# Six of the first group's eight row stores are issued by GpSimd, in pieces of 4 and 8 rows

## What was changed

Of the first group's stores, those with `q` 0 to 5 leave SyncE's queue. GpSimd waits until the first group's 12 units are copied and then issues them as 28 transfers: two sets of three stores, each set in the 14 pieces of `PIECES`, an entry of which names the store in the set, its rows, and its columns. Stores 6 and 7 stay with SyncE, and so do all stores of later groups. A piece's columns are the whole row, the first column alone, or all but the first. The pieces signal a semaphore of their own. The counts that the copiers and SyncE wait for on the old one are lower by 6 transfers.

```diff
+EASED = [[0, 1, 2], [3, 4, 5]]
+PIECES = [(0, slice(0, 4), slice(0, None)), (0, slice(4, 8), slice(0, 1)), (0, slice(8, 16), slice(0, None)),
+          (0, slice(4, 8), slice(1, None)), (1, slice(0, 4), slice(0, 1)), (1, slice(0, 4), slice(1, None)),
+          (1, slice(4, 8), slice(0, None)), (1, slice(8, 12), slice(0, None)), (1, slice(12, 16), slice(0, 1)),
+          (1, slice(12, 16), slice(1, None)), (2, slice(0, 8), slice(0, None)), (2, slice(8, 12), slice(0, 1)),
+          (2, slice(12, 16), slice(0, None)), (2, slice(8, 12), slice(1, None))]
+EASED_STORES = len(EASED) * len(EASED[0])
...
-            eng.wait_ge(stored[1], FOURS * 16)
+            eng.wait_ge(stored[1], (FOURS - EASED_STORES) * 16)
+            eng.wait_ge(eased_stored, len(EASED) * len(PIECES) * 16)
             copy_group(eng, copy, own, FIRST_UNITS + UNITS_PER_GROUP, 1)
...
+        def rows_out(first, tiles, q):
+            size = ROWS * WINDOWS[q] * tiles
+            to = out[bass.ds(first * TILE_SIZE + ROWS * sum(WINDOWS[:q]) * tiles, size)]
+            return to.rearrange("(p c) -> p c", p=ROWS)
+
+        def windows(tiles, buffer, q, rows=slice(0, ROWS), cols=slice(0, None)):
+            begin = SHARED * q + 1
+            end = begin + (WINDOWS[q] if cols.stop is None else cols.stop)
+            return packed[q + rows.start * FOURS:q + (rows.stop - 1) * FOURS + 1:FOURS, buffer,
+                          (begin + cols.start) * tiles:end * tiles]
...
                         if group == 0:
-                            store(0, FIRST_TILES, 1, q)
+                            if q not in sum(EASED, []):
+                                store(0, FIRST_TILES, 1, q)
...
+        @block.gpsimd
+        def _(pool):
+            wait_copied(pool, FIRST_UNITS)
+            for stores in EASED:
+                for n, rows, cols in PIECES:
+                    q = stores[n]
+                    to = rows_out(0, FIRST_TILES, q)[rows, cols.start * FIRST_TILES:(cols.stop or WINDOWS[q]) * FIRST_TILES]
+                    pool.dma_start(to, windows(FIRST_TILES, 1, q, rows, cols)).then_inc(eased_stored, 16)
```

More of the change, by code:

```diff
@@ L86, in pairwise_dots_kernel @@
         stored = [sem(f"stored{b}") for b in range(PACKS)]
+        eased_stored = sem("eased_stored")
         whole_stored = [sem(f"whole_stored{n}") for n in range(WHOLE_UNITS)]
@@ L152, in copy_all @@
                 copy_group(eng, copy, own, turn * GROUP_TURN + FIRST_UNITS, 0)
-                eng.wait_ge(stored[1], turn * FOURS * 16 + FOURS * 16)
+                eng.wait_ge(stored[1], turn * FOURS * 16 + (FOURS - EASED_STORES) * 16)
                 copy_group(eng, copy, own, turn * GROUP_TURN + FIRST_UNITS + UNITS_PER_GROUP, 1)
@@ L156, in copy_all @@
             copy_group(eng, copy, own, LAST_START - UNITS_PER_GROUP, 0)
-            eng.wait_ge(stored[1], (GROUP_TURNS + 1) * FOURS * 16)
+            eng.wait_ge(stored[1], ((GROUP_TURNS + 1) * FOURS - EASED_STORES) * 16)
             for n in range(LAST_UNITS):
@@ L195, in store @@
             def store(first, tiles, buffer, q):
[L196 to L199, removed]
+                sp.dma_start(rows_out(first, tiles, q), windows(tiles, buffer, q)).then_inc(stored[buffer], 16)
             for u in range(SINGLES):
@@ L233, in _ @@
                 store(LAST_START * TILES_PER_UNIT, LAST_TILES, 1, q)
-            sp.wait_ge(stored[1], (GROUP_TURNS + 2) * FOURS * 16)
+            sp.wait_ge(stored[1], ((GROUP_TURNS + 2) * FOURS - EASED_STORES) * 16)
+            sp.wait_ge(eased_stored, len(EASED) * len(PIECES) * 16)
             sp.wait_ge(stored[0], (GROUP_TURNS + 1) * FOURS * 16)
```

## The computation

```python
dot = jnp.einsum('bnd,bmd->bnm', x, x)        # x: (16384, 32, 128) f32
iu, ju = jnp.triu_indices(32, k=1)
return dot[:, iu, ju]                         # (16384, 496)
```

## The kernel as it stood

| | before |
|---|---|
| time, median of 3 runs | 720.05 us |
| the profiled execution's own time | 720.72 us |
| its span in the trace | 718.9 us |
| TensorE, matmul busy | 539.5 us (75%) |
| VectorE busy | 482.9 us (67%) |
| ScalarE busy | 405.5 us (56%) |
| GpSimd busy | 0.2 us (0%) |
| moved by DMA | 304.81 MB, 424 GB/s over the span |
| granted TensorE clock, mean | 0.926 |

### Profiler output for the unedited kernel

The page is one execution under the profiler, slowest core; times in us unless marked ns, Lnnn a source line. Parts: engine busy times, 40 slices in busy tenths (PEclk is TensorE's granted clock), DMA queues, the critical chain, the costliest instruction groups (busy, mean ns, idle before and its releaser), DMA issues.

```text
span 718.9 us, 36087 instructions
## 1 busy us (share of the span) xinstructions
PE 539.5 (75%) x16384; PEld 530.4 (74%) x16384; DVE 482.9 (67%) x1016; ACT 405.5 (56%) x1017; POOL 0.2 (0%) x4
## 2 busy tenths in 40 slices
PE   5677977787787786777877676977776778778775
PEld 5667977787777786777877676977776678778775
DVE  3456986586666685675775766766857657668665
ACT  3346865565555564564665655655646546557554
POOL 0000000000000000000000000000000000000000
PEclk9799999999999999998999999999999999989998
DMA  9999999999999999999999999999999999999996
GB/s 381 423 426 422 428 434 426 435 429 430 433 427 431 429 431 433 432 429 431 432 428 433 432 430 433 431 429 429 433 428 434 431 431 431 432 432 429 430 427 235
DMA packets 17394, 304.81 MB, mean 424 GB/s; under 512 B 3424, under 2 KB 3424, under 8 KB 4064
## 3 DMA queue, kind: packets, MB, share of 16 engines
q1 hardware_dynamic: 16800, 303.54, 98.9%
q10 hardware_dynamic: 576, 1.05, 0.4%
HBM read 268.44 MB, written 36.14 MB: 424 GB/s over the span
## 4 chain that ended last, share of the span: by engine, by line
DMA 70%; PE 26%; issue 2%; SPq 0%; ACT 0%; DVEq 0%; DVE 0%
DMA x<-later_x 70%; PE gram L101 26%; SPq L187 0%; DVEq L68 0%; DVE whole L128 0%; ACT packed L128 0%; ACT packed L130 0%
## 5 line engine op out<-in xcount | busy, mean ns | idle before, releaser
L101 PE MATMUL gram<-x 128*64 128x64 f32 x16384 | 539.5, 232 | 171.8 <-DMA x<-later_x 151.0
L101 PEld LDWEIGHTS gram<-x 128*64 128x64 f32 x16384 | 530.4, 148 | 180.7 <-issue 123.5
L128 DVE COPY packed<-gram 32x512 f32<-32x512 f32 x504 | 343.3, 681 | 228.4 <-PE gram L101 174.4
L128 ACT COPY packed<-gram 32x512 f32<-32x512 f32 x504 | 290.8, 577 | 303.8 <-PE gram L101 249.4
L130 DVE COPY packed<-gram 32x192 f32<-32x192 f32 x504 | 170.1, 338 | 0.0
L130 ACT COPY packed<-gram 32x192 f32<-32x192 f32 x504 | 154.7, 307 | 0.0
L128 DVE COPY whole<-gram 32x512 f32<-32x512 f32 x8 | 5.4, 681 | 1.4 <-PE gram L101 1.3
L128 ACT COPY whole<-gram 32x512 f32<-32x512 f32 x8 | 4.6, 578 | 2.4 <-PE gram L101 2.4
L128 ACT ACT_TABLE_LOAD x1 | 1.3, 1283 | 0.8 <-PEq L246 0.8
L246 POOL MEMSET const-uint8-127<- 128x1 uint8 x1 | 0.1, 102 | 0.0
L246 POOL MEMSET const-bfloat16-1.0<- 128x1 bf16 x1 | 0.1, 101 | 0.0
## 6 DMA issues: line engine op xcount, KB each, us to landing
x<-later_x SPq DMA_DIRECT2D x83, 3072.0 KB, 26.3
dots<-packed SPq DMA_DIRECT2D x52, 342.0 KB, 24.0
dots<-packed SPq DMA_DIRECT2D x52, 270.0 KB, 26.8
x<-first_x SPq DMA_DIRECT2D x4, 1024.0 KB, 7.9
x<-later_x SPq DMA_DIRECT2D x3, 1024.0 KB, 23.4
whole_dots<-whole ACTq DMA_DIRECT2D x4, 256.0 KB, 7.4
dots<-packed SPq DMA_DIRECT2D x4, 228.0 KB, 14.2
dots<-packed SPq DMA_DIRECT2D x4, 180.0 KB, 14.7
```

The costliest lines, as they stand in the source:

```text
L101: last = nc.tensor.matmul(own, x[:, b, cols], x[:, b, cols], start=True, stop=True)
L128: done = copy(to[:, 0:FOURS, :, :], dots)
```

## Timing with the edit

New time over old: 1.0037, so close to no change.

The kernel became slower: 722.71 us (median of 6 runs, 722.48 to 723.03) against 719.98 us (6 runs, 719.57 to 720.49) beside it on the same chip. The ratio is 1.0037, with a 95% interval of 1.0026 to 1.0047, or 2.7 us. The profiled execution after took 722.48 us, with a span of 720.7 us.

A forecast was written before the change was run, and what follows sets the result against it. DMA engines bound the kernel, the slowest setting the end. If the four relieved engines lag, the end comes 1 to 2.5 us earlier, 718.6 us; if all are equal, 0.9 plus about 0.6 later, 721.5. Range 716.8 to 721.8 us.

The forecast's parts named there:

- What bounds the kernel: Whole kernel: DMA engines busy in every slice at 431 GB/s, about 27 GB/s each; the engine furthest behind sets the end.
- a piece of four rows takes four engines: GpSimd's pieces: 32 portions of four rows go round the engines eight times; one-column pieces all fall on the same four.
- four engines would be relieved of 2.8 us of work: First group's six stores: four engines move 75 KB or 2.8 us less, the other twelve 25 KB or 0.9 us more.
- The likeliest case: End of the kernel: the four relieved engines lag by 2 us or more; end 1 to 2.5 us earlier, 718.6 us.
- every piece starts at the same engine: GpSimd's pieces: four engines get ten rows per set, not three, 190 KB or 7 us more; 727 us; any slowdown 0.25.
- The extra transfers: GpSimd's queue: 22 more transfers, small packets of 80 ns per engine, at most 1.8 us each, probably a third.
- the stores' order costs little: First group's stores: the ring lasts through a few us, and 59.6 to 91 us hangs on TensorE anyway; no size given.

## Review

### Why the prediction was wrong

The prediction was 718.6 us, 716.8 to 721.8; the kernel took 722.71 us.

**What bounds the kernel: right.** The forecast said that the DMA engines bound it and that the slowest engine, not the sum, sets the end. From 198 to 660 us the kernel moves 431 GB/s before and after; what differs is the tail, where the DMA share from 700 to 710 us falls from 0.87 to 0.61.

**The step that failed: that a piece of four rows takes four engines "and the next piece the next four".** On that rested the sum by which four engines would be relieved of 2.8 us of work and the other twelve get 0.9 us more. The runs show the reverse: after the pieces, four engines land the next loads 6 to 7 us behind the rest, and the twelve are 1.3 to 2.0 us earlier than before. With four of the stores issued in pieces of four whole rows, which by taking turns would have been even, four engines lag again (a load landed on them at 118.4 to 119.3 us, on the twelve by 111.3 us), and the kernel took 722.96 us. The pieces of four rows therefore always go to the same four engines. The Trainium skill, in "DMA: Bandwidth & Descriptors", section "Why a DMA increments its semaphore by 16 and not by 1", says that GpSimd's transfers of fewer than 16 shares take consecutive engines from a cursor that goes round; this is the rule that the forecast used, and this case's trace does not agree with it. The same section has an exception: some direct copies from GpSimd get 16 shares all the same, a sixteenth of the partitions each, rounded up, so that 100 partitions put data on engines 0 to 14. Taken to four rows, that is one row on each of the same four engines, and with this the trace agrees, though it does not number them. The likeliest case also needed the four relieved engines to be those that lag: before, one engine alone is last at the last 3 MB load, by 3.4 us.

**The main cause of the 2.7 us is this uneven share.** By the diff, if all pieces start at one engine, four engines move ten rows of each set of three stores, four move two, and eight none, where each moved three. The landings show the four lagging engines, but not the other two groups: the twelve are earlier by about the same time. The lag is not made up later: of the four engines, two are 6.6 and 6.7 us behind the eighth of the sixteen landings at 112 us, and 6.5 and 6.7 us at the last 3 MB load, 580 us later; the other two are 9.8 and 10.4 us behind by then. That load landed at 702.2 us instead of 699.6, the last TensorE stretch, 11.43 us in both, started that much later, and the last store landed at 720.2 us instead of 718.5. With the same six stores in 28 slices of columns, all 16 rows each, that load landed at 698.7 us, and the kernel took 720.49 us, 1.0008 times before (0.9998 to 1.0017).

**The rival was named, but mis-sized.** The forecast had "every piece starts at the same engine" as its strongest way to slower, with 7 us and 727 us. The delay is not far from that: right after the pieces the four engines land a load 4.5 to 5.3 us later than the last four did before. But it was added to the end as if all engines had landed together before. Before, the last 3 MB load landed on one engine at 699.6 us, on the next at 696.2, and on most by 694.1. A lag is paid only from where it passes the engine that was last already: 702.2 us is 6.0 us behind 696.2 and only 2.6 us behind 699.6. With only the first three stores in pieces, 14 transfers, the four engines lag 2.5 to 3.5 us, and that load landed at 699.65 us, unchanged; the kernel took 720.92 us, 1.0012 times before (1.0002 to 1.0021).

**The small costs.** The extra transfers, put at no more than 1.8 us from packets of 80 ns, cost at most 0.17% (1.2 us) together with the issue by GpSimd, by the interval of the run in slices of columns; the 4-byte packets took 9 ns each. The forecast that the stores' order costs little was right in the time and wrong in the trace: the copiers wait 12.3 us for the pieces, TensorE up to 4.5 us at once for the copiers, and little or none of it reaches the end: in the run in slices of columns the same wait was 11.1 us, with no measurable loss. The DMA engines stay busy meanwhile (431 GB/s from 90 to 144 us), and TensorE is busy for 75% of the span alone.

### What to carry to other kernels

Where DMA is busy to the end, count bytes by engine, not in total: a transfer of few rows may put all its work on the same few engines, and a few us of extra work given to them early still hold up the last load. Test it with the same number of transfers in a shape that all engines share. And a wait that stands out, here 12 us, is not the cause until a run that keeps it shows the loss.

### What the runs showed of the hardware

- A transfer of GpSimd's left 32 packets in its queue whatever its shape: 896 for 28 pieces of 4 or 8 rows, 896 for 28 slices of 16 rows, 512 for 16 pieces of 4 rows, 448 for 14 pieces of 4 or 8. A 4-row piece has four packets with rows and 28 of 4 bytes. Between loads its packets take turns with theirs: the landings of the 28 pieces run from 55.3 to 105.3 us, about 1.8 us a piece, which is two of the loads' packets of 24,576 bytes at 0.912 us. The Trainium skill, in "DMA: Bandwidth & Descriptors", section "Queues, rings and completion order", says that an engine takes turns between queues by packet, and gives some 9 to 17 descriptors as a packet's usual size; the turn is seen here, but after every row.
- An engine's time for such a row hardly varies (0.912 us in 60% of them between 300 and 700 us of the packet records before), yet one engine falls slowly behind: the 16 landings of the load that lands at 112 us lie within 1.8 us, those of the last 3 MB load within 7.5 us, and the last one is then alone by 3.4 us. With uneven shares an engine that is not among the four falls behind in the same way, and further, as far as the landings can be followed: at the last 3 MB load it is about 9.4 us behind the eighth of the sixteen landings with the change, 9.8 us with four stores in pieces of four rows, and 7.2 us with three stores in pieces, against 6.0 us before and 5.1 us with slices of columns. Why is open, and so is whether it adds to the time.
